# A two-layer graph network on one core: 16 of 128 rows of every fourth gather are fetched by single register-addressed transfers

**Trace summary.** One profiled execution on the slowest core, in us unless ns is written; L12 is line 12 of the kernel. 1 busy time (PEld: TensorE's weight loads), 2 busy tenths in 40 slices (PEclk: granted clock), 3 DMA queues, 4 the chain that ended last, 5 costly groups with the idle time before them and its releaser, 6 DMA issues. The chain is left out here.

```text
span 4449.8 us, 77768 instructions
## 1 busy us (share of the span) xinstructions
PE 3274.3 (74%) x15999; PEld 2383.3 (54%) x16000; DVE 2699.0 (61%) x12039; ACT 1488.0 (33%) x2782; POOL 3003.7 (68%) x2621
## 2 busy tenths in 40 slices
PE   7557877777777777777777778887566766766676
PEld 3245666666566666666666666676333434433345
DVE  6356666667666666666666667767344444444457
ACT  2224444445444444454444445634000000000005
POOL 0258888888888888888888887621666666666643
PEclk9779889899888889899888889999677787777788
DMA  4655555555555555555555555755333333333323
GB/s 146 205 162 93 94 94 93 94 94 94 92 94 94 93 93 94 94 92 93 94 92 93 94 93 85 129 153 163 92 90 91 91 90 92 90 91 91 91 64 114
DMA packets 336087, 455.23 MB, mean 102 GB/s; under 512 B 53568, under 2 KB 282524, under 8 KB 335772
## 3 DMA queue, kind: packets, MB, share of 16 engines
q0 software_dynamic: 199680, 327.32, 39.4%
q1 hardware_dynamic: 116844, 105.48, 8.1%
q10 hardware_dynamic: 19248, 19.66, 1.3%
HBM read 296.41 MB, written 155.62 MB: 102 GB/s over the span
## 5 line engine op out<-in xcount | busy, mean ns | idle before, releaser
L607 POOL DMA_INDIRECT sum<-arena,sidx x832 | 1322.5, 1590 | 299.5 <-issue 245.8
L596 POOL DMA_INDIRECT arena<-p_tab,esrc x832 | 818.2, 983 | 459.6 <-issue 420.8
L637 POOL DMA_INDIRECT arena<-x_tab,esrc x832 | 795.5, 956 | 435.5 <-issue 189.4
L888 PE MATMUL ps<-arena 128*125 x1760 | 707.2, 491 | 440.6 <-DVE arena L1636 223.2
L754 PE MATMUL ps<-arena 128*128 128x256 f32 x1664 | 570.6, 503 | 371.4 <-ACT arena L1008 367.7
L791 PE MATMUL ps<-w,arena 128*128 128x256 f32 x3328 | 833.9, 383 | 3.9 <-ACT arena L1018 3.9
L888 PEld LDWEIGHTS ps<-arena 128*125 128x125 f32 x1760 | 392.4, 240 | 741.3 <-issue 678.5
L1636 DVE TENSOR_TENSOR arena<-ps,arena 125x257 f32 x880 | 374.7, 426 | 649.4 <-remote 232.5
L754 PEld LDWEIGHTS ps<-arena 128*128 128x128 f32 x1664 | 398.0, 251 | 477.5 <-issue 409.1
L791 PEld LDWEIGHTS ps<-w,arena 128*128 128x128 f32 x3328 | 567.7, 191 | 121.2 <-issue 4.7
L1397 DVE TENSOR_TENSOR arena<-ps,arena 128x256 f32 x880 | 372.7, 424 | 424.1 <-issue 237.7
(11 more groups left out here) (186 smaller groups left out, 3971.9 us busy)
## 6 DMA issues: line engine op xcount, KB each, us to landing
arena<-loc_tab SPq DMA_DIRECT2D x220, 125.0 KB
arena<-sum SPq DMA_DIRECT2D x200, 128.0 KB, 2.2
sum<-scr ACTq DMA_DIRECT2D x3, 6400.0 KB
arena<-p_tab,esrc POOLq DMA_INDIRECT x832
sum<-arena,sidx POOLq DMA_INDIRECT x832
arena<-x_tab,esrc POOLq DMA_INDIRECT x832
sum<-scr SPq DMA_DIRECT2D x1, 6400.0 KB
arena<-x_tab SPq DMA_DIRECT2D x50, 128.0 KB, 2.0
```

The costliest lines, as they stand in the source:

```text
L596: pool.indirect_dma_start(out=ring0[:, tile % RING, :], out_offset=None, in_=p_tab[:, :], in_offset=bass.IndirectOffsetOnAxis(ap=esrc[:, t ...
L607: pool.indirect_dma_start(out=sums[u][:, :], in_=tot[:, par, u, :], in_offset=None, out_offset=bass.IndirectOffsetOnAxis(ap=sidx[:, par, u ...
L637: pool.indirect_dma_start(out=ring[:, tile % LATER_RING, 0:D], out_offset=None, in_=x1_tab[:, :], in_offset=bass.IndirectOffsetOnAxis(ap=e ...
L888: nc.tensor.matmul(ps[0:NB, u, 0:CW], same1[:, par, u, :], ring[:, bass.ds(at[u], 1), :].rearrange("p a c -> p (a c)"), start=True, stop=T ...
```

**Timings so far.**

- median of three runs: 4454.6 us
- profiled execution, its own time: 4451.57 us
- its span: 4449.8 us
- busy: GpSimd: 3003.7 us, 68%
- busy: TensorE matmul: 3274.3 us, 74%
- busy: VectorE: 2699.0 us, 61%
- busy: ScalarE: 1488.0 us, 33%
- first gather of stage one: at 182.44 us
- last scatter-add of stage one: at 2904.21 us
- first and last gather of stage two: at 3102.07 and 4301.25 us
- share of the DMA engines, 1500 to 2000 us: 0.56
- the same, 3400 to 3800 us: 0.31

**Computes.**

```python
# layer 0, per edge, i = src, j = dst
x = concat(h[ei], h[ej], d2)
msg = silu(x @ mW1 + mb1)
msg = layer_norm(msg, ln_g, ln_b)
msg = silu(msg @ mW2 + mb2)
agg = segment_sum(msg, ei, 6250)
y = silu(concat(h, agg) @ uW1 + ub1) @ uW2 + ub2
x = layernorm(x + (h + y))

# layer 1
msgs = x[src]
agg = segment_sum(msgs, dst) / max(counts, 1)
x = layernorm(x + relu(agg @ W.T + b))
```

**Change tried.** In the last tile of each quad GpSimd gathers rows 0 to 111 only. The other 16 are fetched by one transfer of one row (1 KB) each. The row numbers are first copied from `esrc` to a small table in DRAM and back into four partitions of `vtab`, from where they are loaded into registers, four at a time. In stage one the sync queue issues all 16; in stage two the sync queue and ScalarE's queue issue eight each. The consumers also wait for the semaphores `s_rows`. The semaphores of `BLOCK` are listed by layer now.

```diff
+SINGLE = 16
+MANY = P - SINGLE
+PER_LOAD = 4
...
+    one_tab = nc.dram_tensor("one_tab", (SINGLE, TILE_QUADS), i32, kind="Internal").ap()
...
+        srow = [vtab[1 + i:2 + i, 0:PER_LOAD * TILE_QUADS].rearrange("p (j q) -> p j q", j=PER_LOAD)
+                for i in range(SINGLE // PER_LOAD)]
...
+        def part_of(u):
+
+            return MANY if u == QT - 1 else P
+
+        def single_rows(eng, regs, q, r, table, to, landed_):
+
+            eng.load(regs, srow[r][:, :, bass.ds(q, 1)])
+            for j in range(PER_LOAD):
+                row = eng.snap(regs[j], min_val=0, max_val=ROWS - 1)
+                p = MANY + r * PER_LOAD + j
+                eng.dma_start(to[p:p + 1], table[bass.ds(row, 1), :]).then_inc(landed_, 16)
+
+        def later_rows(eng, name, loads):
+
+            regs = [eng.alloc_register(f"{name}_row{j}") for j in range(PER_LOAD)]
+            eng.wait_ge(s_x1st, STORES)
+            eng.wait_ge(s_single, 32)
+            eng.wait_ge(s_padrows, 16 * 2)
+            for q in range(TILE_QUADS):
+                tile = QT * q + QT - 1
+                if tile >= LATER_RING - BEHIND:
+                    eng.wait_ge(e[1]["agg"], tile - (LATER_RING - BEHIND) + 1)
+                for r in loads:
+                    single_rows(eng, regs, q, r, x1_tab, ring[:, tile % LATER_RING, 0:D], s_rows[q % WIDE])
...
             def store_places():
+                sp.wait_ge(s_esrc, 1)
+                sp.dma_start(one_tab[:, :], esrc[MANY:P, QT - 1:TILE_QUADS * QT:QT],
+                             allow_slow_non_contiguous=True).then_inc(s_single, 16)
+                sp.wait_ge(s_single, 16)
+                sp.dma_start(vtab[1:1 + SINGLE // PER_LOAD, 0:PER_LOAD * TILE_QUADS],
+                             one_tab.rearrange("(r j) q -> r (j q)", j=PER_LOAD)).then_inc(s_single, 16)
                 sp.wait_ge(s_wvis, 5)
...
             def step_0(q, k_):
                 if live(q + LAG + 2, QUADS) and not (isinstance(q, int) and q + LAG < 0):
                     place_rows(q + LAG + 2, (k_ + LAG) % 2)
+                g = q + LAG + 1
+                if live(g, TILE_QUADS):
+                    if later(g, 4):
+                        sp.wait_ge(e[0]["pre"], QT * (g - 3))
+                        sp.sem_inc(s_turn_sp, 1)
+                    if later(g, RING_QUADS):
+                        sp.wait_ge(e[0]["silu"], 2 * (g - RING_QUADS + 1))
+                        sp.sem_inc(s_turn_sp, 1)
+                    sp.load([sp_slot], tslot[:, bass.ds(g, 1)])
+                    first = sp.snap(sp_slot, min_val=0, max_val=RING - QT)
+                    to = ring0[:, bass.ds(first + (QT - 1), 1), :].rearrange("p a d -> p (a d)")
+                    for r in range(SINGLE // PER_LOAD):
+                        single_rows(sp, sp_rows, g, r, p_tab, to, s_rows[(k_ + LAG + 1) % 4])
...
-            sp.wait_ge(s_x1st, STORES)
+            later_rows(sp, "sp_later", (0, 1))
...
                     pool.indirect_dma_start(
-                        out=ring0[:, tile % RING, :], out_offset=None, in_=p_tab[:, :],
-                        in_offset=bass.IndirectOffsetOnAxis(ap=esrc[:, tile:tile + 1], axis=0))\
+                        out=ring0[0:part_of(u), tile % RING, :], out_offset=None, in_=p_tab[:, :],
+                        in_offset=bass.IndirectOffsetOnAxis(ap=esrc[0:part_of(u), tile:tile + 1], axis=0))\
...
+                m = part_of(tile % QT)
                 pool.indirect_dma_start(
-                    out=ring[:, tile % LATER_RING, 0:D], out_offset=None, in_=x1_tab[:, :],
-                    in_offset=bass.IndirectOffsetOnAxis(ap=esrc[:, tile:tile + 1], axis=0))\
+                    out=ring[0:m, tile % LATER_RING, 0:D], out_offset=None, in_=x1_tab[:, :],
+                    in_offset=bass.IndirectOffsetOnAxis(ap=esrc[0:m, tile:tile + 1], axis=0))\
...
                     pe.wait_ge(s_ring[k_], (q // WIDE + 1) * (16 * QT))
+                    pe.wait_ge(s_rows[k_], (q // WIDE + 1) * (16 * SINGLE) + (rows_before if k_ < 4 else 0))
...
+            later_rows(ac, "act_later", (2, 3))
...
                     dve.wait_ge(s[f"gat{k_}"], (v // 4 + 1) * (16 * QT))
+                    dve.wait_ge(s_rows[k_], (v // 4 + 1) * (16 * SINGLE))
```

More of the change, by code:

```diff
@@ L260, in gnn @@
                                                      sem("s_padrows"))
+        s_single, s_turn_sp = sem("s_single"), sem("s_turn_sp")
+        s_rows = [sem(f"s_rows{i}") for i in range(WIDE)]
+        rows_before = TILE_QUADS // 4 * (16 * SINGLE)
         s_slots, s_esrct, s_esrc = sem("s_slots"), sem("s_esrct"), sem("s_esrc")
@@ L269, in gnn @@
         e = [{n: sem(f"e{l}_{n}") for n in EDGE[l]} for l in range(2)]
-        BLOCK = ["load0", "load1", "xcopy", "half", "agg", "cnt", "cols", "colev", "hmm", "hpre", "hid", "hcols", "hcolev",
-                 "omm", "oadd", "res", "stat", "mom", "newt", "norm"]
-        k = [{n: sem(f"b{l}_{n}") for n in BLOCK} for l in range(2)]
+        BLOCK = [["load0", "load1", "xcopy", "half", "agg", "cols", "colev", "hmm", "hpre", "hid", "hcols", "hcolev",
+                  "omm", "oadd", "res", "stat", "mom", "newt", "norm"],
+                 ["load0", "load1", "cnt", "cols", "colev", "omm", "res", "stat", "mom", "newt"]]
+        k = [{n: sem(f"b{l}_{n}") for n in BLOCK[l]} for l in range(2)]
         s_scaled, s_lastnorm = sem("s_scaled"), sem("s_lastnorm")
@@ L461, in step_0 @@
                     place_rows(q + LAG + 2, (k_ + LAG) % 2)
+                g = q + LAG + 1
[11 more added lines that the diff above has]
+                        single_rows(sp, sp_rows, g, r, p_tab, to, s_rows[(k_ + LAG + 1) % 4])
+            sp_rows = [sp.alloc_register(f"sp_row{j}") for j in range(PER_LOAD)]
+            sp_slot = sp.alloc_register("sp_slot")
+            sp.wait_ge(s_single, 32)
+            sp.wait_ge(s_constc, 8)
+            sp.wait_ge(s_padrows, 16 * 2)
+            for par in (0, 1):
+                sp.wait_ge(s_pst[par], 32 * BLOCKS // 2)
+            sp.wait_ge(s_esrc, 4)
+            sp.wait_ge(s_bias, 6)
+            sp.wait_ge(s_q3, BLOCKS)
             message_loop(sp, step_0)
```

**Effect.** The edit cost 50.1% of the run time.

The kernel takes 6685.04 us after the change (median of eight runs) against 4452.89 us before in the same comparison: ratio 1.5007, 95% interval 1.4987 to 1.5028. The profiled execution took 6670.27 us, its span is 6668.5 us.

A forecast was written before the change was run, and what follows sets the result against it. The prediction took GpSimd to set the pace in stage one and its gathers again in stage two. It summed 4454.6 - 17 - 13 + 20 + 10 = 4455, said 4462 us for uncertain queue costs, range 4425 to 4620.

The forecast's parts named there:

- What bounds the kernel: GpSimd sets the pace of stage one, one quad every 12.70 us; in stage two its gathers again, with some waits.
- The saving: Shorter gathers on GpSimd save 0.08 us a quad: 17 us in stage one, some 13 us in stage two.
- A single row at 0.45 us of issue: Sync queue, stage one: register-addressed pairs take 0.89 us, so a row about 0.45 us and 16 rows 7.2 us.
- The register loads at 0.3 us each: Sync queue, stage one: four register loads a quad, put at 0.3 us each.
- The sum of the queue: Sync queue, stage one: rows and register loads need 8 to 9 us a quad, under GpSimd's 12.70.
- The preparation: Before stage one: index table written and read back element by element stalls the sync queue, 10 us more.
- The slower start: GpSimd's first 16 quads, 7.5 us each before, take some 20 us more with the sync queue at about 8.7 us.
- Stage two, 3.6 us and two loads on each queue under 5.0: Stage two: 8 rows on each of two queues take 3.6 us and two loads, under four gathers' 5.0 us.
- The slower rival: Stage one: rows at 0.89 us, 14.3 us per 16, make the sync queue the bound; about 4790 us; slower 0.50.

**Why the prediction was wrong.**

The forecast was 4462 us, practically unchanged, with a range up to 4620 us and even chances of a slower kernel; 6685 us was measured. The main cause: the sync queue needs 21.1 us for a quad (four tiles) of stage one where GpSimd needs 12.7 us, because row numbers are loaded into registers four times a quad and each of the 16 single rows is issued with its addresses from registers. With 16 single-row transfers a quad from fixed rows to fixed places the kernel took 4544.6 us. The step that failed is the price of the queue's loop, put at 8 to 9 us a quad.

- **What bounds the kernel: right.** GpSimd set the pace of stage one at 12.70 us a quad. With fixed rows and places for the single rows it does so again, and stage one lasts 2752 us, against 2722 before the change.
- **The saving, put at 0.08 us a quad and 30 us in all: wrong.** It assumed that a good part of a gather's 0.95 us goes by its rows. The gather of 112 rows took 0.93 us in the same trace where one of 128 took 0.95, those of 120 rows 0.98. With 288 shorter gathers alone, and nobody fetching the other rows, the kernel took 4478.6 us against 4479.3. This agrees with the Trainium skill, "DMA: Bandwidth & Descriptors", section "Anatomy of one DMA — SWDGE (gpsimd) path", where descriptor generation is small and variable: "You can emit a lot of descriptors before the incremental cost shows up".
- **A single row at 0.45 us of issue, from pairs of transfers with 0.89 us: wrong for stage one, and the step that mattered together with the next.** Those pairs had one address from a register, in DRAM, and for that form the number holds, as stage two shows with 0.43 us. Measured pitches on the sync queue are 0.26 us with no register, 0.43 us with the DRAM row from a register, 0.65 us with the place in SBUF from one, 0.78 us with both. Stage one has both: 12.4 us a quad instead of 7.2. With the registers loaded once and the addresses left, the kernel took 5355 us; with fixed rows but moving places 5035 us; with both fixed, and a loop that turns once in 16 quads instead of once in four, 4545 us.
- **The register loads at 0.3 us each: wrong.** No row stood behind this number. A load of four registers takes 0.90 to 0.91 us, with the instructions around it about 1.03; taking out 832 of them shortened stage one by 1118 us, 1.34 us each. Most of the 0.3 us above 1.03 is the stall at the turn of the loop, which vanished with the loads: about 5 us at each of 47 turns. The Trainium skill, "DMA: Bandwidth & Descriptors", section "Latency and other measured facts", puts the floor of a tensor_load at about 600 ns. The load of four registers is above it, but a load of one register, the slot of the ring, takes 0.45 us on the same queue (509.63 us in the trace after the change), and the measured number decides.
- **The sum of the queue, 8 to 9 us a quad under 12.70: wrong, and the step that the outcome hangs on.** 12.4 + 4.1 for loads + about 2.7 for the place of the slot and the two transfers that were there anyway is 19, and the stall of 5.9 us once in four quads makes it about 21.
- **The preparation, put at 10 us: right in kind, too small.** It cost 23.8 us; the sync queue waited 21.7 us for the table of row numbers to be written element by element.
- **The slower start, put at 20 us: right in kind, ten times too small.** The first scatter-add came 337.5 us after the first gather, not 127.0, and nothing later made up for it. A part of the miss is a reading: the 120 us of GpSimd's warm-up before the change hold 72 gathers, which are 18 quads at 6.7 us and not 16 at 7.5. The rest is the queue, whose first two blocks of 16 rows took 32.6 and 23.3 us and the later ones about 15.
- **Stage two, 3.6 us and two loads on each queue under 5.0: the rows were right, the loads wrong.** Eight rows take 8 x 0.43 = 3.4 us, but a load takes 1.12 us here, so that eight rows and two loads take about 5.7 us where the queue runs smoothly, above GpSimd's 5.0, and there are stretches in which it steps by 0.70 us. A quad takes 7.5 us instead of 5.8. With the change in stage two alone the kernel took 4883 us, against 4457 before.
- **The slower rival: right in kind, wrong in price.** It said that the sync queue becomes the bound at 0.89 us a row, 14.3 us a quad, 4790 us, which lay outside the range it belonged to. A row with its share of a load does take 1.04 us, and what stood around the rows, another 4.5 us a quad with the stall at the turn, was in neither sum. As every microsecond above 12.7 counts 208 times, pricing the whole loop would have mattered more than the chance of it.

**What to carry to other kernels.**

Before work is moved from a busy engine to an idle queue, price the queue's whole loop: loads of registers, each address that comes from one, its own old work, the turn of the loop; and compare it with the period of the engine that it is to help. Eight rows a quad cost 5.5%, sixteen cost 50%: there is a threshold where the helper's period passes the old bound. A helper just under the bound is still too slow: at 12.4 us a quad when it ran smoothly, against 12.7, its slow blocks brought it to 14.3, and the kernel to 5035 us. And look first whether the piece taken away costs anything: here 16 of 128 rows were worth 0.02 us.

**What was not expected of the hardware.**

**A queue has slow stretches.** In stage two the sync queue's instructions run at full pace and then, for several microseconds, step by 0.70 us, whatever they are. The chain after the change, 5208 to 5224 us:

```profile
5210.25 0.71 SPq L393
...
5212.49 0.69 SPq L391
...
5216.24 0.24 SPq L395
...
5216.67 0.24 SPq L395
...
5216.96 1.10 SPq L391
```

An address operation (L393) of 0.71 us is one of 0.04 us a moment later. The loop of stage one has such steps too: 0.69 us each at 2608.18, 2608.91 and 2609.61 us, just behind the turn. Their cause is open. In stage two the queue of instructions moved 29 packets in 500 us (5200 to 5700), against 3 in as long a window before the change, which points to the fetching of instructions. But with fixed rows and moving places the blocks of stage one took 10.46 us or up to 13.5 us while that queue moved 2 packets in 500 us (1500 to 2000).

**The turn of a loop can stall a queue for over 5 us.** For this stall the packets do agree with fetching: the queue of instructions moved 32 packets from 2000 to 2500 us in the kernel with the stall, and 2 in the one with the registers loaded once, where a turn takes 0.6 us. The number alone is no sign of a stall: before the change it was 51 (1500 to 2000), and the sync queue had time to spare. The Trainium skill, "Runtime: NRT & Kernel Launch", section "Instruction fetch mechanics", says that a taken branch to a target outside the fetched pages waits for a transfer of that page; the place of the stall and these packets agree with it. No run varied the length of the loop by itself.

**A queue issues slowly while the DMA engines are full.** With fixed rows and places, the first three quads still took 18 us each. The DMA engines were full with the clearing of the sum tables then. The sync queue's timeline of this kernel:

```profile
243.44 18.16 SPq L393 DMA_DIRECT2D arena<-p_tab  x16
...
271.38 5.10 SPq L393 DMA_DIRECT2D arena<-p_tab  x16
```

And its DMA view from 226 to 264 us (queue, packets, MB, share of the 16 engines; q10 is ScalarE's queue with the clearing, q1 the sync queue):

```profile
q10 hardware_dynamic: 12093, 12.36, 94.7%
...
q1 hardware_dynamic: 332, 0.29, 2.3%
```

A transfer of 1 KB took 18.16/16 = 1.14 us to issue beside that, and 0.32 us right after it. This coincidence was not tried by itself; it is part of the slower start.
